# A gated cross-attention block with a routed feed-forward: setup moved beside the projections, two router weights multiplied, transfers of the last tail in lots

### What does this kernel compute?

```
x = x + tanh(g_xattn) * attention(layernorm(x), keys and values from concat(ctx, layernorm(x)))  # causal on x, out @ Wout + bout
h = layernorm(x)
red    = h @ w_red                                  # 256 -> 16
logits = red @ (wg / max(norm(wg, axis=1), 1e-4)).T # 16 -> 8 experts
idx, score = argmax and maximum of softmax(logits)
x = x + tanh(g_ffn) * score * expert_idx(h)         # gelu, 256 -> 1024 -> 256
```

### What was edited?

Setup keeps the constants and the first loads; the gates, the output and router weights are loaded after the projection weights and prepared during the first two sequences. The two router matrices are multiplied once, so that a tail makes its logits in one product. The four output pieces of a tail become three, the logits leave PSUM by ScalarE, and the pieces stand at other steps. Half of the value buffer's fill remains, now on VectorE. In the last sequence one weight split is cut in two; in `experts` the inverse sums are spread in three lots (they were two), the pads stored in four lots, and the last tail's later pieces stand one tile earlier.

```diff
+X_PIECES, T_PIECES, LOGITS, RANKS = (0, 1, 2), (3, 4), 5, 6
...
-def project(nc, c, ar, x, ctx, wq, wkv, parts_d, v_d, before):
+def project(nc, c, ar, late, tail_weights, x, ctx, wq, wkv, parts_d, v_d):
...
+        ctx_in = [sem(f"ctx_in{p}") for p in range(2)]
...
-            sp.dma_start(xc[p][:, 0:NB, :], ctx[bass.ds(b, 1)].rearrange("a (n p) d -> p (a n) d", p=P)).then_inc(x_in[p], 16)
+            sp.dma_start(xc[p][:, 0:NB, :], ctx[bass.ds(b, 1)].rearrange("a (n p) d -> p (a n) d", p=P)).then_inc(ctx_in[p], 16)
             sp.dma_start(xc[p][:, NB:KB, :], x[bass.ds(b, 1)].rearrange("a (n p) d -> p (a n) d", p=P)).then_inc(x_in[p], 16)
 
         def first_loads(sp):
             load(sp, 0, 0)
             sp.dma_start(wq_s[:], wq.rearrange("(c p) n -> p c n", p=P)).then_inc(w_in, 16)
             sp.dma_start(wkv_s[:], wkv.rearrange("(c p) n -> p c n", p=P)).then_inc(w_in, 16)
+            late.load(sp, *tail_weights)
             load(sp, 1, 1)
 
-        def fill(pool, p):
-            pool.memset(vs[p][:], 1.0).then_inc(ones_set, 1)
-
-        before(first_loads, lambda pool: fill(pool, 0))
+        def fill(dve, p):
+            dve.memset(vs[p][:].rearrange("p a b c d -> p (a b c) d")[:, :, DH:32], 1.0).then_inc(ones_set, 1)
+
+        setup(nc, c, first_loads, lambda dve: fill(dve, 0))
...
-                fill(pool, 1)
+                late.root(pool)
...
                     if isinstance(i, int) and i == 0:
+                        if p == 0:
+                            late.scale(dve)
+                            fill(dve, 1)
+                            late.keep_columns(dve)
+                        else:
+                            late.keep_product(dve)
                         select(2 * p)
                         select(2 * p + 1)
...
                 normalise(0, 0)
+                late.norms(dve)
...
+                        if u == 3 and isinstance(b, int) and b == 0:
+                            late.tanh(act)
...
-                        pe.wait_ge(x_in[p], 32 * i + 32)
+                        pe.wait_ge(ctx_in[p], 16 * i + 16)
...
+                    if isinstance(i, int) and i == 0:
+                        if p == 0:
+                            late.columns(pe)
+                        else:
+                            late.product(pe)
...
-        dve.tensor_tensor(row[:, n, 0:D], p.bank(n)[:, 0:D], tl.xres[:, n, :], ALU.add).then_inc(p.read(n), 1)
+        dve.tensor_tensor(row[:, n:n + m, 0:D], p.bank(n)[:, 0:m * D].rearrange("p (n d) -> p n d", d=D), tl.xres[:, n:n + m, :],
+                          ALU.add).then_inc(p.read(n), 1)
...
-    if j < 4:
+    if j in X_PIECES:
         pe.wait_ge(tl.ot_done, KC * tb + KC)
-        for k in range(KC):
-            ins = pe.matmul(ps[:, 0:D], tl.ot[k][:, j * P:(j + 1) * P], c["wout"][:, k, :], start=k == 0, stop=k == KC - 1)
-    elif j < 6:
+        for m in range(2 if j == 2 else 1):
+            for k in range(KC):
+                ins = pe.matmul(ps[:, m * D:(m + 1) * D], tl.ot[k][:, (j + m) * P:(j + m + 1) * P], c["wout"][:, k, :],
+                                start=k == 0, stop=k == KC - 1)
+    elif j in T_PIECES:
         pe.wait_ge(tl.hn_done, 2 * tb + 2)
+        k = j - T_PIECES[0]
         for n in range(NB):
-            ins = pe.transpose(ps[:, n * P:(n + 1) * P], tl.xres[:, n, (j - 4) * P:(j - 3) * P], c["ident"][:])
-    elif j == 6:
-        pe.wait_ge(p.read(5), p.count(5))
-        for k in range(KC):
-            ins = pe.matmul(ps[0:GD, :], c["wred"][:, k, :], tl.hT[:, k, :], start=k == 0, stop=k == KC - 1)
-    elif j == 7:
-        pe.wait_ge(p.read(6), p.count(6))
+            ins = pe.transpose(ps[:, n * P:(n + 1) * P], tl.xres[:, n, k * P:(k + 1) * P], c["ident"][:])
+    elif j == LOGITS:
+        pe.wait_ge(p.read(T_PIECES[1]), p.count(T_PIECES[1]))
         for n in range(NB):
-            ins = pe.matmul(ps[:, n * E:(n + 1) * E], tl.redT[:, n * P:(n + 1) * P], c["wgT"][:], start=True, stop=True)
+            for k in range(KC):
+                ins = pe.matmul(ps[:, n * E:(n + 1) * E], tl.hT[:, k, n * P:(n + 1) * P], c["wrg"][:, k, :], start=k == 0, stop=k == KC - 1)
...
-        ins = act.activation(tl.redT[:], p.bank(j)[0:GD, :], ACT.Copy)
+        ins = act.activation(tl.lg[:].rearrange("p n e -> p (n e)"), p.bank(j)[:, 0:NB * E], ACT.Copy)
...
-        TAIL_ROW = {(1, 10): 0, (1, 12): 1, (1, 14): 2, (2, 0): 3, (2, 14): 7, (3, 2): 8}
-        TAIL_COL = {(2, 8): 4, (2, 10): 5, (2, 12): 6}
+        TAIL_ROW = {(1, 10): 0, (1, 12): 1, (1, 14): 2, (3, 2): RANKS}
+        TAIL_COL = {(2, 9): T_PIECES[0], (2, 10): T_PIECES[1], (2, 12): LOGITS}
...
+                        if q == 3 and last:
+                            split_w2(b, 1, (0,))
                         clear(b, kind, q, 2)
                         if q == 3 and last:
-                            split_w2(b, 1)
+                            split_w2(b, 1, (1,))
...
-                TAIL_DVE = ((1, 10), (1, 11), (1, 12), (1, 13), (1, 14), (1, 15), (2, 0), (2, 1), (2, 1), (2, 2), (2, 5), (2, 14),
-                            (2, 15), (2, 15), (3, 0), (3, 0), (3, 1), (3, 1), (3, 2), (3, 2), (3, 3), (3, 4))
+                TAIL_DVE = ((1, 10), (1, 11), (1, 12), (1, 13), (1, 14), (1, 15), (2, 1), (2, 1), (2, 2), (2, 5), (2, 13),
+                            (2, 14), (2, 14), (2, 15), (2, 15), (3, 1), (3, 1), (3, 2), (3, 2), (3, 3), (3, 4))
...
+class Late:
...
+    def load(self, sp, g_x, g_f, wout, bout, w_red, wg):
+        c = self.c
+        sp.dma_start(self.wg_s[:], wg).then_inc(self.wg_load, 16)
+        sp.dma_start(self.wred[:], w_red.rearrange("(k p) n -> p k n", p=P)).then_inc(self.wg_load, 16)
+        sp.dma_start(self.gates[:, 0:1], g_x.rearrange("(a n) -> a n", a=1).to_broadcast([P, 1])).then_inc(self.gate_load, 16)
+        sp.dma_start(self.gates[:, 1:2], g_f.rearrange("(a n) -> a n", a=1).to_broadcast([P, 1])).then_inc(self.gate_load, 16)
+        sp.dma_start(c["wout"][:], wout.rearrange("(k p) n -> p k n", p=P)).then_inc(self.wload, 16)
+        sp.dma_start(c["boutb"][:], bout.rearrange("(a n) -> a n", a=1).to_broadcast([P, D])).then_inc(self.wload, 16)
+
+    def tanh(self, act):
+        act.wait_ge(self.gate_load, 32)
+        act.activation(self.tg[:], self.gates[:], ACT.Tanh).then_inc(self.tanh_done, 1)
+
+    def root(self, pool):
+        pool.wait_ge(self.sum_done, 1)
+        pool.tensor_tensor(self.wn2[:], self.wn[:], self.c["half"][0:E, 0:1], ALU.pow).then_inc(self.root_done, 1)
+
+    def norms(self, dve):
+        dve.wait_ge(self.wg_load, 32)
+        dve.tensor_tensor(self.wsq[:], self.wg_s[:], self.wg_s[:], ALU.mult).then_inc(self.step, 1)
+        dve.wait_ge(self.step, 1)
+        dve.tensor_reduce(self.wn[:], self.wsq[:], AX.X, ALU.add).then_inc(self.sum_done, 1)
+
+    def scale(self, dve):
+        c = self.c
+        dve.wait_ge(self.root_done, 1)
+        dve.tensor_scalar(self.wn3[:], self.wn2[:], 1e-4, None, ALU.max).then_inc(self.step, 1)
+        dve.wait_ge(self.step, 2)
+        dve.reciprocal(self.wni[:], self.wn3[:]).then_inc(self.step, 1)
+        dve.wait_ge(self.step, 3)
+        dve.tensor_scalar(self.wgn[:], self.wg_s[:], self.wni[:, 0:1], None, ALU.mult).then_inc(self.scaled, 1)
+        dve.wait_ge(self.tanh_done, 1)
+        dve.tensor_copy(c["tgf"][:], self.tg[:, 1:2])
+        dve.wait_ge(self.wload, 32)
+        dve.tensor_scalar(c["boutb"][:], c["boutb"][:], self.tg[:, 0:1], None, ALU.mult)
+        wo = c["wout"][:].rearrange("p q n -> p (q n)")
+        dve.tensor_scalar(wo, wo, self.tg[:, 0:1], None, ALU.mult)
+
+    def columns(self, pe):
+        pe.wait_ge(self.scaled, 1)
+        for k in range(KC):
+            pe.transpose(self.ps[0:GD, k * P:(k + 1) * P], self.wred[:, k, :], self.c["ident"][:])
+        pe.transpose(self.ps[0:GD, D:D + E], self.wgn[:], self.c["ident"][0:E, 0:E]).then_inc(self.tr, 1)
+
+    def keep_columns(self, dve):
+        dve.wait_ge(self.tr, 1)
+        dve.tensor_copy(self.both[:], self.ps[0:GD, 0:D + E]).then_inc(self.tr_out, 1)
+
+    def product(self, pe):
+        pe.wait_ge(self.tr_out, 1)
+        for k in range(KC):
+            ins = pe.matmul(self.ps[:, k * E:(k + 1) * E], self.both[:, k * P:(k + 1) * P], self.both[:, D:D + E], start=True, stop=True)
+        ins.then_inc(self.tr, 1)
+
+    def keep_product(self, dve):
+        dve.wait_ge(self.tr, 2)
+        dve.tensor_copy(self.c["wrg"][:].rearrange("p k e -> p (k e)"), self.ps[:, 0:KC * E])
+
+
+def setup(nc, c, first_loads, fill):
...
-                sp.dma_start(gates[:, 0:1], g_x.rearrange("(a n) -> a n", a=1).to_broadcast([P, 1])).then_inc(load, 16)
-                sp.dma_start(gates[:, 1:2], g_f.rearrange("(a n) -> a n", a=1).to_broadcast([P, 1])).then_inc(load, 16)
-                sp.dma_start(wg_s[:], wg).then_inc(load, 16)
-                sp.dma_start(c["wred"][:], w_red.rearrange("(k p) n -> p k n", p=P)).then_inc(load, 16)
```

(147 more changed lines are left out.)

14 lines of the change are left out of this document (6 added, 8 removed).

### What did one profiled run look like?

How to read it: one execution, slowest core, us unless ns; L and a number is a source line. 1 busy time by engine, 2 the same in 40 slices (tenths; PEclk the granted TensorE clock), 3 DMA queues, 4 the chain that set the end, 5 groups by cost and what they waited for, 6 DMA issues and landing times. The chain is left out here.

```text
span 1162.4 us, 28245 instructions
## 1 busy us (share of the span) xinstructions
PE 1101.3 (95%) x8552; PEld 610.9 (53%) x8553; DVE 813.3 (70%) x1418; ACT 709.0 (61%) x1574; POOL 384.8 (33%) x391
## 2 busy tenths in 40 slices
PE   5999998999999999999999999999998799989997
PEld 2666663434343444344344344443342589879996
DVE  5744458787768878877877887887783276666664
ACT  2656543777567667766766766767678434534442
POOL 4644340223414424423432442441443132121121
PEclk9999997999999999999999999999999899999999
DMA  4689997687658567676595596596622676577662
GB/s 149 231 310 306 317 280 195 134 139 145 138 100 154 115 145 148 108 166 134 107 182 120 103 186 133 95 156 129 132 62 82 225 223 215 184 241 237 232 233 91
DMA packets 98408, 197.15 MB, mean 170 GB/s; under 512 B 18397, under 2 KB 59039, under 8 KB 92192
## 3 DMA queue, kind: packets, MB, share of 16 engines
q1 hardware_dynamic: 94928, 187.77, 65.7%
q0 software_dynamic: 3408, 8.46, 2.0%
HBM read 136.71 MB, written 55.13 MB: 165 GB/s over the span
## 5 line engine op out<-in xcount | busy, mean ns | idle before, releaser
L128 DVE TENSOR_REDUCE nm<-psA 128x1 f32<-128x640 f32 x500 | 493.9, 1020 | 139.8 <-PE psA L123 136.6
L1153 ACT ACTIVATE wide<-psS 128x512 f32<-128x512 f32 (+1 forms) x896 | 454.1, 574 | 171.4 <-PE psS L1199 167.1
L1199 PE MATMUL psS<-W 104*128 104x512 bf16 (+3 forms) x1024 | 304.2, 343 | 5.9 <-DMA W<-mT 2.4
L1211 PE MATMUL psO<-wide,W 128*32 128x512 f32 (+3 forms) x2048 | 225.5, 524 | 2.8 <-POOL wide L1030 2.8
L121 PE MATMUL psA<-W 96*128 96x512 bf16 x500 | 193.6, 387 | 9.6 <-DVE nm L128 6.9
L1030 POOL TENSOR_SCALAR_AFFINE_SELECT wide<-wide 128x512 f32<-128x512 f32 x128 | 78.8, 637 | 364.5 <-ACT wide L1153 364.4
L1199 PEld LDWEIGHTS psS<-W 104*128 104x128 bf16 x1024 | 86.7, 98 | 190.7 <-ACT wide L1153 131.7
L1517 ACT ACTIVATE wide<-fH,b1T 128x128 f32<-128x128 f32 x312 | 89.3, 368 | 113.6 <-PE fH L1646 109.9
L122 PE MATMUL psA<-W 96*128 96x128 bf16 x500 | 150.6, 301 | 0.0
L1646 PE MATMUL fH<-hh,W 128*128 128x128 bf16 x1872 | 120.8, 222 | 1.5 <-DVE hh L1559 1.5
L1646 PEld LDWEIGHTS fH<-hh,W 128*128 128x128 bf16 x1872 | 114.0, 100 | 5.3 <-issue 3.1
(11 more groups left out here) (201 smaller groups left out, 1115.7 us busy)
## 6 DMA issues: line engine op xcount, KB each, us to landing
W<-w_split SPq DMA_DIRECT2D x39, 1024.0 KB
W<-qk_parts SPq DMA_DIRECT2D x192, 128.0 KB, 5.1
qk_parts<-part SPq DMA_DIRECT2D x16, 1152.0 KB, 7.4
v_quads<-vs SPq DMA_DIRECT2D x8, 2048.0 KB, 9.3
W<-v_quads SPq DMA_DIRECT2D x32, 512.0 KB, 7.1
stage<-in_L_ffn_w_dram SPq DMA_DIRECT2D x32, 512.0 KB, 4.5
W<-qk_parts SPq DMA_DIRECT2D x192, 64.0 KB, 4.6
w_split<-W SPq DMA_DIRECT2D x16, 512.0 KB, 5.1
```

The lines of the kernel that those rows point to most:

```text
L128: return dve.tensor_reduce(c[f"nm{q % 2}"][:, i, h:h + 1], ps[:, 0:TM + (i + 1) * P], AX.X, ALU.max, negate=True)
L1153: act.activation(pr[g % 2][:, h, 512 * k:512 * k + width(bank)], psS[cols_r.bank(kind, "exp", q, u, k)][:, 0:width(bank)], ACT.Exp).then_i ...
L1199: ins = pe.matmul(ps[:, at:at + nq], ks[q][0:SROWS + MROWS, h, kb * P:(kb + 1) * P], qs[q][0:SROWS + MROWS, h, q0:T], start=True, stop=True)
L1211: ins = pe.matmul(psO[32 * h:32 * h + 32, q0:T], vq[q][:, kb, h, :], pr[g % 2][:, h, at:at + T - q0], start=kb == 0, stop=kb == KB - 1)
```

### What were the times without the change?

| | before |
|---|---|
| median, three runs | 1168.12 us (1167.83 to 1171.51) |
| profiled execution, its own time | 1164.12 us |
| its span in the trace | 1162.4 us |
| TensorE busy | 1101.3 us (95%) |
| VectorE / ScalarE / GpSimd busy | 813.3 / 709.0 / 384.8 us |
| granted TensorE clock, mean | 0.985 |
| TensorE busy in 0 to 24 us | 10.22 us |
| TensorE busy in 900 to 950 us | 40.18 us |
| TensorE busy in 950 to 1035 us | 77.69 us |
| longest idle of TensorE before the value products, released by GpSimd | 2.8 us |

### What was predicted before the run?

TensorE, busy 1101 of 1162 us, was taken to bound the kernel, so matmul and idle time removed come off nearly one for one. Start 1.5, batches 11 and end 7 made 19.5 us: 1149.5 us, range 1143 to 1160.

### Did it help?

Run time went down by 1.1%.

The kernel after the change takes 1155.24 us (median of four runs, 1154.72 to 1158.33) against 1167.97 us before: a ratio of 0.9891, 95% interval 0.9864 to 0.9918, so 12.7 us or 1.1% less. The profiled execution took 1154.80 us with a span of 1153.0 us, 9.4 us under the span before.

What follows compares the result with a forecast made beforehand.

Steps and rivals of the forecast that it cites:

- the start: Setup and projections: first context load issued earlier, gain 4.5 us less 3 for late VectorE work, net 1.5 us.
- the batches: Attention with its tails: later transposes save 7.0 us, the router product 6 over eight, less 2; sum 11 us.
- the end: After the attention: pad lots 5 us, the spread in three lots 1.2, split weights 1; sum 7 us.
- 5 for the pads: End: storing pads in lots of two lets the next tile's row load go sooner, freeing 5 us.
- 1 for the weight split in two: End: splitting the weights in two parts frees 1 us, of 2.8 idle in the table.
- The charge of 3 us: First two batches: VectorE's late work delays the next batch's first subtraction; 1.6 us charged for each, 3 in all.
- The gain of 4.5: Start: projections begin some 3 us earlier, and 1.6 us goes as no slow fill runs beside the normalisation.
- 2 us for tighter rings: Batches: 2 us given back from the saving for tighter PSUM rings.
- 0.8 was forecast for the shorter router: Each batch: eight matmuls taking 1.9 us replace reduction and router product of 1.89 and 1.05, saving 0.8 us.
- the whole 1.0 of the wait before the transposes: Batches: moving the transposes a step later ends TensorE's wait for ScalarE's normalised rows, 7.0 us in total.

### Why was the prediction right, and where its sum was wrong?

The forecast was faster, 1149.5 us, within 1143 to 1160; measured were 1155.24 us against 1167.97, 12.7 us less where 18.5 were forecast. (The forecast's terms add up to 19.5, which from 1168.12 gives 1148.6.) In the profiled executions, which differ by 9.4 us, the start gained 3.9 where 1.5 were forecast, the batches lost 1.5 where 11 were to be gained, and the end gained 7.0 where 7 were forecast. The direction and the end of the kernel were right; one large term failed, and the time still fell inside the range because the range was 17 us wide and the start gave more than forecast.

**The main cause of the measured gain** is the end of the kernel and its start. From the last shift product of the attention to the end the kernel takes 272.0 us instead of 279.0. With the eight pad stores put back in one go it took 275.5 there, at the same granted clock, and 3.5 us more in all, with a wait of 4.2 us at the transposes: so about half of the end's gain is the lots of pads. The other 3.5 us hold the inverse sums spread in three lots, the shorter router and the granted clock, which over the first 66.6 us of the end was 0.92 before and 0.97 after; they were not separated. The clock's part can be 2 us: in another execution with the same end and 0.92 there (the one with the late loads taken out of the setup block) the end took 274.1 us. The start brings 3.9 us: the first context load goes out at 0.79 us instead of 3.59, and the first transposes start at 7.25 instead of 10.87.

**The end: forecast 7 us, came out at 7.0.** The terms inside were off: 5 for the pads, measured about 3.5, since with lots TensorE still waits 2.1 us once; 1 for the weight split in two, of which the trace shows 0.2 (TensorE waits 2.6 us for GpSimd at its value products, 2.8 before). And part of the 7.0 may be the granted clock, so that the total agrees so well is in part luck.

**The start: forecast 1.5 us net, measured 3.9.** The charge of 3 us for the late work in the first two sequences was near: the lead is 7.7 us at the projection's first value products and 3.9 when the attention begins. Against the usual 18.96 us, the first three sequences after those products took 1.0, 1.9 and 0.9 us more, 3.8 in all. The gain of 4.5 was too small. TensorE no longer idles in front of its second transposes, and it runs at its later pace sooner: the four rows of one product took 3.78 us at 21.64 us before, and 1.98 at 15.97 after, though the granted clock reads 1.00 around both; why the first products are slow no run shows. And what held the start was taken for the end of the small work and the landing of loads. After the change it is the setup's end, which waits for the queue to have issued twelve transfers: with eight of them issued behind it the first transposes came at 4.89 us instead of 7.25.

**The batches: forecast 11 us, measured a loss of 1.5; this step failed.** The prediction held that TensorE bounds the attention, so that matmul time and waits taken from it come off the end one for one, less 2 us for tighter rings. In the attention TensorE did get 7.6 us less to do, but it was idle 9.0 us more: the two stretches of a sequence that hold a tail's pieces went from about 25.5 and 24.06 us to 26.13 and 23.89. With one of the tail's pieces gone, VectorE came to a cast of four elements a partition while GpSimd was at a subtraction; and the router's two differences, moved a step earlier, fell beside GpSimd's masking. They took 1.58, 0.49 and 0.67 us instead of 0.16 to 0.51, 0.18 and 0.18; the row maxima behind them came late, and TensorE waited 20.3 us for maxima where it had waited 6.9. (For the differences, stretching and place were not separated: moved a step on, with nothing else changed in their stretch, it took 22.9 us.) With only GpSimd's subtraction of 2.13 us replaced by a memset of 0.95, the cast fell to 0.37 and its stretch to 25.01 us. With the cast merely moved a step later it took 0.16 us, but stood in a row with three other pieces between two maxima, and the stretch still took 25.86. With VectorE's pieces set apart and no matmul changed, the two stretches took 25.05 and 22.92 us and the kernel 1141.34, 13.9 us less than after the change. So the saving was there: 1.14 us a tail in the second stretch, where 0.8 was forecast for the shorter router (the forecast's own numbers, 1.89 and 1.05 less 1.9, give 1.04), and nearly half a microsecond in the first, where the forecast had the whole 1.0 of the wait before the transposes. Of that 1.0, a new wait of 0.7 us took most: in the same stretch TensorE now stops for an exponential that ScalarE gets to late; its normalised rows stand before it, though no run tested that.

**What the profile of before could have told.** VectorE's row maxima already ended waits of TensorE (6.9 us, in the table of waits one line under the 7.0 that the forecast took), and there were two buffers between them. TensorE was 95% busy, and yet in each stretch it was bound by whichever of the two was late there; the change took one of VectorE's pieces away and moved six of its operations to earlier steps. The forecast looked at TensorE's rows of a tail and never at VectorE's and GpSimd's beside them.

### What carries over to other kernels?

When pieces of work are moved by a step, read what the other engines do at the new place and not only whether there is room: a cast that takes 0.16 us alone took 1.6 beside a GpSimd operation in six tails of seven, and TensorE waited nearly as long (1.1 us instead of 1.4) when it stood in a row with three others between two maxima that TensorE was waiting for. Spread such pieces one to a gap, away from GpSimd's long operations. Keep single loads that the main engine needs soon out from behind a run of stores on the same queue, and do not let a setup block end with transfers that nobody in the next block needs yet.

### What did the runs show of the hardware?

- A VectorE cast of 128x4 took 0.16 us alone and 1.58 beside a GpSimd subtraction of 128x1024, ending 0.02 us after it; beside a memset of 0.95 us it took 0.37 and ended 0.03 us after it. Row maxima read from PSUM in the same time kept their 0.82 to 1.23 us.
- The two copies of the selector rows took 5.46 us beside GpSimd's subtractions, two of which lasted 6.36 us instead of 2.3, and 4.49 us where these were done before. Both sides pay.
- After the change, the stretch with a tail's later pieces took 23.89 or 23.90 us in all six sequences, so a difference of 0.2 us in it could be read from single profiled executions, while whole runs of one kernel spread by 3 to 7 us.
- The first stretch of the attention, with no tail in it, took 20.9 us at a granted clock of 0.81, 21.4 at 0.79 and 22.3 at 0.75, whatever the kernel.
- Eight pad stores held the queue for 8.3 to 8.8 us, two of them for 1.6 to 2.0; a load behind them went out after the last one, and TensorE waited up to 5.6 us for it.
